# The fifth batch's h: transposed by VectorE in blocks and by transfers, instead of by TensorE

### What is the reference?

```python
h = relu(layernorm(x))
q, k, v = h @ Wq + bq, h @ Wk + bk, h @ Wv + bv          # 8 heads of 64
scores = q @ k.T / 8 + (1 - adj) * -1e9                   # per head
x = x + (softmax(scores) @ v) @ Wo + bo

h = relu(layernorm(x))
x = x + (adj @ h) @ W1 + b1
```

### What was edited?

One constant goes from 5 to 4. Batch 4 then takes the path of batches 5, 6 and 7: its normalisation is in step 11 instead of step 12, followed by two block transposes on VectorE and sixteen transfers issued by SyncE, ahead of the store of batch 0's output and the load of batch 5. The sixteen TensorE transposes of step 13 are gone, and so is the wait of step 14's scores for the drained score banks. hT is made from SBUF instead of PSUM, in step 13 as before.

```diff
         h_blocks_ready, h_turned_ready = sem("h_blocks_ready"), sem("h_turned_ready")
-        FIRST_BY_BLOCKS = 5
+        FIRST_BY_BLOCKS = 4
         QUADS = P // QUAD
```

### Where does the old version spend its time?

One profiled execution on the slowest core, in us unless ns is written; L12 is line 12 of the kernel. 1 busy time (PEld: TensorE's weight loads), 2 busy tenths in 40 slices (PEclk: granted clock), 3 DMA queues, 4 the chain that ended last, 5 costly groups with the idle time before them and its releaser, 6 DMA issues.

```text
span 339.0 us, 10994 instructions; the slowest of 8 cores (338.2 to 339.0 us)
## 1 busy us (share of the span) xinstructions
PE 332.4 (98%) x4527; PEld 314.7 (93%) x4527; DVE 245.3 (72%) x698; ACT 222.0 (65%) x583; POOL 180.4 (53%) x213
## 2 busy tenths in 40 slices
PE   7999999999999999999999999999999999999996
PEld 7989999899899999999999999999999999999885
DVE  4787878688779665888469785698758763668663
ACT  2778877677877476674766658674766756775340
POOL 2264856666399527373294724765254642874341
PEclk9999999999999999999999999999999999999999
DMA  6969500000001030000340013300240001000103
GB/s 176 268 177 224 155 2 2 2 3 4 2 2 33 2 127 2 2 3 6 47 137 3 2 25 65 102 2 3 31 98 2 3 22 44 3 2 0 64 0 126
DMA packets 24010, 16.71 MB, mean 49 GB/s; under 512 B 13708, under 2 KB 18328, under 8 KB 23960
## 3 DMA queue, kind: packets, MB, share of 16 engines
q1 hardware_dynamic: 23800, 15.48, 16.9%
q0 software_dynamic: 160, 0.52, 0.9%
HBM read 10.23 MB, written 4.19 MB: 43 GB/s over the span
## 4 chain that ended last, share of the span: by engine, by line
PE 86%; DVE 4%; DMA 3%; SPq 2%; ACT 2%; issue 1%; POOL 1%; POOLq 0%; ACTq 0%; DVEq 0%
PE dense L912 37%; PE dense L856 24%; PE probT L1017 9%; PE score L998 7%; PE probT L980 4%; DMA xr<-L_gnn_Wv 3%; PE dense L1136 2%; PE score L1136 1%; SPq L259 1%; PE dense L1153 1%; DVE hT_lo L599 1%; DVE pT_lo L599 1%; ACT prob L553 1%; SPq L269 1%; PE score L835 0%
## 5 line engine op out<-in xcount | busy, mean ns | idle before, releaser
L402 POOL TENSOR_TENSOR prob<-prob,rtotal 128x512 f32<-128x512 f32 x64 | 65.8, 1042 | 71.3 <-DVE rtotal L672 71.3
L553 ACT ACTIVATE prob<-logit,low 128x256 f32<-128x256 f32 x128 | 64.3, 504 | 29.8 <-DVE low L725 28.8
L856 PE MATMUL dense<-hT_hi,wq_hi 64*128 64x256 f32 x208 | 58.3, 280 | 0.1
L856 PE MATMUL dense<-hT_hi,wk_hi 64*128 64x256 f32 x208 | 58.3, 280 | 0.0
L856 PE MATMUL dense<-hT_hi,wk_lo 64*128 64x256 f32 x208 | 57.8, 278 | 0.0
L856 PE MATMUL dense<-hT_hi,wq_lo 64*128 64x256 f32 x208 | 57.8, 278 | 0.0
L856 PE MATMUL dense<-hT_lo,wq_hi 64*128 64x256 f32 x208 | 57.6, 277 | 0.0
L856 PE MATMUL dense<-hT_lo,wk_hi 64*128 64x256 f32 x208 | 57.6, 277 | 0.0
L690 DVE SCALAR_TENSOR_TENSOR omain<-probT,bias_cols,orest 64x256 f32<-64x256 f32 x64 | 30.6, 478 | 32.8 <-ACT orest L495 31.6
L725 DVE CUSTOM_DVE_ANT_0 logit<-score,mask 128x256 f32<-128x256 f32 x128 | 48.5, 416 | 6.4 <-PE score L998 6.4
L361 POOL TENSOR_TENSOR oT_lo<-omain,oT_hi 128x256 fp32r<-128x256 f32 x32 | 23.6, 739 | 52.0 <-ACT oT_hi L499 52.0
(11 more groups left out here) (199 smaller groups left out, 1113.1 us busy)
## 6 DMA issues: line engine op xcount, KB each, us to landing
xr<-x SPq DMA_DIRECT2D x7, 512.0 KB, 4.1
out<-xr SPq DMA_DIRECT2D x7, 512.0 KB, 3.0
h<-h_blocks SPq DMA_DIRECT2D x48, 32.0 KB, 2.0
stage<-L_gnn_Wq SPq DMA_DIRECT2D x4, 256.0 KB, 6.0
stage<-L_gnn_Wk SPq DMA_DIRECT2D x4, 256.0 KB, 6.5
xr<-L_gnn_Wv SPq DMA_DIRECT2D x2, 512.0 KB, 8.1
stage<-L_gnn_Wo SPq DMA_DIRECT2D x4, 256.0 KB, 3.8
stage<-L_gnn_weight SPq DMA_DIRECT2D x4, 256.0 KB, 8.8
```

Of the source, the lines that this page charges most:

```text
L402: pool.tensor_tensor(prob[:, e, :, :], prob[:, e, :, :], rtotal[:, e * NT:(e + 1) * NT].unsqueeze(2).to_broadcast((P, NT, N)), ALU.mult).t ...
L553: act.activation(prob[:, e, t, :], logit[:, e, t, :], ACT.Exp, bias=low[:, k:k + 1], scale=-1.0, accum_out=total[:, k:k + 1]).then_inc(exp ...
L856: mm = pe.matmul(accs[part][:, 0:N], (wq, wk)[part][s][own, k, cols(c)], hT_of(n // PAIRS)[m][own, k, :], start=(phase == 0 and k == 0 and ...
```

### How fast was the old version?

| | before |
|---|---|
| time, median of 3 runs | 341.55 us (341.48 to 341.69) |
| the profiled execution's own time | 340.79 us |
| span in the profile, slowest core | 339.0 us |
| TensorE busy | 332.4 us (98%) |
| VectorE busy | 245.3 us (72%) |
| ScalarE busy | 222.0 us (65%) |
| GpSimd busy | 180.4 us (53%) |
| all recorded waits of TensorE | 3.6 us, none between 66 and 180 us |
| TensorE transposes of h, `score<-ident,h` (64x64) | 64 of 222 ns, four batches |
| one issue of a transfer `h<-h_blocks` on SyncE | 611 ns (median of 48) |

### What did the forecast say?

The prediction took TensorE, busy for 98% of the span, to bound the kernel where the change acts. With all added work off the path, 341.55 - 0.55 = 341.0 us, range 340.5 to 341.5 us.

### Faster or slower?

Run time stayed within half a per cent, down by 0.24%.

| | before | after |
|---|---|---|
| time, median of 12 runs each | 341.49 us (341.04 to 342.26) | 340.53 us (340.30 to 341.24) |
| ratio | | 0.9976, 95% interval 0.9967 to 0.9984 |
| the profiled execution's own time | 340.79 us | 340.38 us |
| span, slowest core | 339.0 us | 338.6 us |
| TensorE busy, instructions | 332.4 us, 4527 | 331.7 us, 4511 |

The kernel became 0.96 us faster by the medians; the ratio of 0.9976 makes it 341.49 x 0.0024 = 0.82 us, with an interval of 341.49 x (0.0016 to 0.0033) = 0.55 to 1.13 us. A step is measured here from the first transpose of the probabilities (`probT<-ident,prob`) on TensorE to the next such start.

What follows compares the result with a forecast made beforehand.

Steps and rivals of the forecast that it cites:

- The size, from the step and not from the records: Step 13 on TensorE: removing the sixteen transposes of batch 4's h saves 0.55 us, between readings of 0.49 and 0.59 us.
- Everything added stays off the path: VectorE in step 11 and SyncE: added work delays step 12's logits perhaps 1.2 us, but not the path.
- SyncE's issue time: SyncE: issuing sixteen transfers takes about 9.8 us, putting back batch 0's store and batch 5's load, off the path.
- the strongest way to end slower: Late load of batch 5 or late step 12 logits pushing the probabilities: TensorE waits about 1.5 us, giving 342.5 us.
- a change within 0.2%: Whole kernel: time within 0.2% of before, chance 0.62; faster by over 0.2% had 0.31, slower by over 0.2% 0.07.

### Why was the prediction right, and where it was off?

**The cause.** The kernel became faster because the sixteen TensorE transposes of batch 4's h no longer take issue time on an engine that is the bottleneck in that step. The work of a core is cut into 32 steps, each counted from the first transpose of one pair of heads' probabilities on TensorE to the next such start; batch 4's h was transposed in step 13. Step 13 shrank from 11.20 to 10.65 us on all eight cores, 0.55 us, and the 164.4 us behind it kept their length. Leaving out fourteen of those transposes in the kernel before, with nothing else of the change (batch 4's h is then mostly wrong data), shortened the step to 10.76 us and the time to 340.83 us against 341.38 (ratio 0.9978). Putting sixteen back into the changed kernel brought the step back to 11.20 us, and the time could not be told from that of the kernel before (341.07 us, ratio 1.0006, interval 0.9991 to 1.0022). Sixty-four of them gave 12.7 us and a ratio of 1.0050.

**The size, from the step and not from the records: right.** The records give a transpose 0.22 us, which for sixteen would be 3.6 us. The forecast took 0.55 us instead, between two readings: the 0.49 us that the transposes hold in the chain of waits, and the 0.59 us by which step 13 exceeded step 17, which has the same products for batch 5 but no TensorE transposes of h. The second reading is 0.04 us too large: it goes from the chain's first score product to the next, and the chain counts 15 transposes of probabilities ahead of one and 16 ahead of the other. From turn to turn the two steps take 11.20 and 10.66 us. The trace after shows 0.55 us less. The Trainium skill, page "Perfetto Trace Analysis", section "Identifying the Most-Contended Engine", warns that the busy share of matmuls is no good measure of how close a kernel is to its roofline, because matmuls are pipelined. Recorded durations misled here too: 222 ns are recorded for each transpose and 0.55 / 16 = 0.034 us paid. The slope from sixteen to sixty-four transposes is (12.72 - 11.20) / 48 = 0.032 us each. The Trainium skill, page "TensorE: Matmul & The Clock Gate", section "Back-to-back issue gap", puts the issue floor between isolated matmuls of up to 64 columns at about 25 ns and says that for small ones this isolated gap is too low where weights are loaded in the stream. The 32 to 34 ns here lie above that floor, which agrees.

**Everything added stays off the path: right.** The forecast held that batch 4's normalisation and two block transposes, now in step 11 on VectorE, would delay only work that nobody waits for. They filled an idle stretch of 1.4 us (the normalisation itself takes 1.40 us there, 0.99 us in its old place), the logits of step 12 came 0.96 us later (about 1.2 us were expected), and step 12 still took 10.65 us.

**SyncE's issue time: mis-sized, without effect.** SyncE now issues sixteen transfers of h's blocks ahead of the store of batch 0's output and the load of batch 5. This was put at 16 x 0.61 = 9.8 us from the median of one issue. The sixteen issues took 12.46 us, one of them 2.52 us, and the store and the load moved by 12.5 and 12.7 us. A row of the kernel before had shown it: the same sixteen issues for batch 5 took 12.61 us there. The statistics that need the load of batch 5 start about 4 us after it landed, so the strongest way to end slower, a late load or late logits that hold TensorE up for 1.5 us, did not come about.

**The whole: forecast 0.55 us, measured 0.82 us by the ratio and 0.96 us by the medians.** The forecast of 341.0 us and the range of 340.5 to 341.5 us held the measured 340.53 us, but only by 0.03 us, and that is in part luck: the range was built around the step's gain, and the measured gain is larger than the step's. The largest chance went to a change within 0.2%, while the measured one is 0.24% (interval 0.16 to 0.33%). The profiled 0.55 us is 0.16% and lies at the edge of that interval.

No run puts the excess of about 0.3 us over the step down to the rest of the change. Leaving out the fourteen transposes alone, without that rest, shows an excess of the same size: 0.75 us by the ratio (0.24 to 1.23), where the step lost 0.44 us. And with the transposes put back, all of the rest gave a ratio of 1.0006, though that interval still allows a gain of 0.3 us. The time is that of the slowest of eight cores. The mean span of all eight fell by 0.65 us (338.81 to 338.16 us, good to 0.12 us), 0.10 us more than the step; the slowest core fell by 0.83 us (good to 0.3 us). The 0.10 us need not belong to the change: the mean spans of all five altered kernels lie 0.05 to 0.18 us below what their steps say, also with the sixteen transposes put back (0.17 us). The other 0.18 us lie in how far the slowest core is behind the mean, 0.83 us before and 0.65 us after, a difference within the scatter (0.2 us). What spreads the cores is mostly the start: over the cores of the two profiles the first turn of the probabilities falls between 21.9 and 23.2 us, and the stretch from it to step 13 takes between 104.60 and 105.29 us, while everything behind step 13 agrees to 0.04 us up to about 302 us. That this spread fell differently in the two sets of executions by chance is likely, but not shown.

### What carries over to other kernels?

Price what leaves a pipelined engine by the time it holds in the chain, or by comparing two otherwise equal steps with and without it, not by the recorded durations: here 0.034 us against 0.222 us each. And price each place separately: leaving out the same transposes for four batches instead of one was expected to give 1.9 us, but only two of the four places paid in full, 0.42 and 0.45 us, and the mean span of the eight cores fell by 0.92 us. Behind the third, GpSimd became the bottleneck at once: the step without the transposes and the next one took 8.40 + 8.69 us before and 7.96 + 9.12 us after. Behind the fourth, the next step took longer, in part as a longer wait for drained banks (0.7 us against 0.3 us), and the two steps together stayed within 17.5 to 17.9 us. Work moved to idle engines is free only as long as their next deadline holds. The sixteen transfers of the change left the load of batch 5 a margin of about 4 us ahead of its statistics (142.97 - 138.9), where it had had 143.03 - (121.44 + 4.0) = 17.6 us. And price a row of equal issues by what a whole row took in the trace (12.61 us), not by sixteen medians (9.8 us).

### What did the runs show of the hardware?

- Sixteen transfers of 32 KB issued one after the other by SyncE took 12.46 us, 0.78 us each on average, although the median issue was 0.61 us: one of the sixteen took 2.52 us. Among all 64 in the profile the longest took 2.58 us.
- The block transpose of a 128x512 fp32 tile on VectorE took 0.68 us, and it only turns each 32 by 32 block in itself; sixteen transfers with a median landing time of 2.0 us do the rest. The Trainium skill, page "VectorE: DVE Perf Modes", section "The three transpose paths", says that VectorE's transpose cannot leave its 32 by 32 blocks, and the kernel is built accordingly.
- Reading SBUF twice instead of PSUM and SBUF, the split of hT's low half took 1.78 us for both pieces instead of 1.29 us on VectorE, and 1.15 instead of 1.09 us for the high half on ScalarE.
- The granted TensorE clock stayed at 0.999 to 1.000, the 2.4 GHz level, in all profiles, with and without the sixty-four transposes.
